# Four reorderings in a two-layer graph, mixer and experts kernel

### Which function is being tuned?

```python
# layer one
h  = relu(segment_sum(edge_weight * LN(x)[src], dst) @ W + b)      # messages
h += rmsnorm(linear_attention(rmsnorm(LN(x))) @ w_out + b_out)     # 4 heads of 32
x  = x + LN(x) + h                                                 # the stream
t  = LN(x); out = t
for e in range(8):                                                 # experts, top 2 of 8 by softmax
    out += combine[:, e:e+1] * (gelu(t @ w1[e] + b1[e]) @ w2[e] + b2[e])
x  = x + out
# layer two
f  = LN(x)
m  = f @ w1.T + segment_sum((f @ w3.T + b3)[src], dst) @ w2.T      # messages
y  = linear_no_attn(LN(f)) + f                                     # 8 heads of 32
y += gelu(LN(y) @ W1.T + b1) @ W2.T + b2                           # the mixer's hidden layer of 1024
x  = x + m + y
x  = x + slice_attention(LN(x))                                    # 8 heads, 64 slices
```

### What was edited?

VectorE's `indices` moves ahead of the first `block_stats`, `tables` and `vectors` one block earlier. `w_ready`, which builds the block weights of layer two when all their loads are there, leaves the end of `fold`'s stage for the first pass of `experts`, behind the first bias. In the experts the transposes of the finished, normed tile, their copy, their product and its sums move one slot later. In the mixer the transposes of `e_yb` move behind the hidden layer's second product, and so behind the slice transposes `f_cs`.

```diff
 # TensorE, experts
                 if prv:
                     t = 2 * prv[0] + prv[1]
-                    if e == 2:
+                    if e == 3:
                         pe.wait_ge(*t_fs.done(t + 1))
...
                         by_feature(6, XN[0:TK, t, :]).then_inc(t_T.s, 1)
-                    if e == 3:
+                    if e == 4:
                         pe.wait_ge(*t_Tc.done(t + 1))
                         two(bank(6, TK, 2 * D), t_fT, WA).then_inc(t_A.s, 1)
 # TensorE, mixer
-                if nxt:
-                    pe.wait_ge(*e_yh.done(n + 1))
-                    by_feature(0, e_yb[w]).then_inc(e_T.s, 1)
                 if c:
                     f_cs(b, *c)
                 if now:
...
                     ins.then_inc(e_y.s, 1)
+                if nxt:
+                    pe.wait_ge(*e_yh.done(n + 1))
+                    by_feature(0, e_yb[w]).then_inc(e_T.s, 1)
                 if c:
                     f_ct(*c)
 # ScalarE, experts
-                    if e == 2:
+                    if e == 3:
                         act.wait_ge(*t_T.done(t + 1))
                         copy(t_fT, blocks(6, 128, TK)).then_inc(t_Tc.s, 1)
 # VectorE
             for b in range(NB):
+                if b == 0:
+                    indices()
                 block_stats(b)
                 if b == 0:
-                    indices()
+                    tables()
                 if b:
                     block_bias(b - 1)
                 if b == 1:
-                    tables()
-                if b == 2:
                     vectors()
...
             fold(0, 1, 32 ** -0.5, range(G0 - FOLD_GROUPS, G0))
-            w_ready()
             dve.drain().then_inc(phase, 1)
             dve.wait_ge(*ended(2))
...
-                if e == 4:
+                if e == 5:
                     dve.wait_ge(*t_A.done(t + 1))
...
                 if nxt and e == 0:
                     m_early(e, *nxt)
+                    if not now:
+                        w_ready()
```

### What does the profiler show before the change?

The page is one execution under the profiler, slowest core; times in us unless marked ns, Lnnn a source line. Parts: engine busy times, 40 slices in busy tenths (PEclk is TensorE's granted clock), DMA queues, the critical chain, the costliest instruction groups (busy, mean ns, idle before and its releaser), DMA issues. The chain is left out here.

```text
span 1679.9 us, 27062 instructions
## 1 busy us (share of the span) xinstructions
PE 1464.0 (87%) x9314; PEld 1263.9 (75%) x9314; DVE 909.3 (54%) x3010; ACT 538.7 (32%) x1463; POOL 1159.5 (69%) x1024
## 2 busy tenths in 40 slices
PE   1777799999999999999969788789899998999769
PEld 0666798889898888888736676678787887888557
DVE  5554465666566565656459832345565555555512
ACT  2531343334243343334323310123333333333210
POOL 4674878778787878874067777588877787777140
PEclk9998999999999999999989997789999999999969
DMA  6733333333333333331034333233323332333102
GB/s 159 195 86 86 84 79 86 82 80 86 81 85 82 84 81 85 82 84 40 7 102 107 85 79 87 58 81 79 81 73 78 77 81 75 80 78 81 44 9 74
DMA packets 133763, 136.22 MB, mean 81 GB/s; under 512 B 81741, under 2 KB 107103, under 8 KB 133627
## 3 DMA queue, kind: packets, MB, share of 16 engines
q0 software_dynamic: 108800, 109.79, 25.8%
q1 hardware_dynamic: 23624, 23.74, 4.9%
q10 hardware_dynamic: 1202, 0.95, 0.3%
HBM read 123.89 MB, written 9.60 MB: 79 GB/s over the span
## 5 line engine op out<-in xcount | busy, mean ns | idle before, releaser
L655 POOL DMA_INDIRECT big<-table,src_i x425 | 517.3, 1217 | 155.3 <-issue 97.6
L655 POOL DMA_INDIRECT KQ<-table,src_i x425 | 524.7, 1235 | 133.3 <-issue 112.4
L749 PE MATMUL pb<-stg,big 128*128 128x125 f32 x2400 | 318.7, 280 | 0.5 <-ACT stg L1240 0.5
L749 PEld LDWEIGHTS pb<-stg,big 128*128 128x128 f32 x2400 | 296.5, 195 | 7.0 <-issue 1.4
L749 PEld LDWEIGHTS pb<-onehot,big 125*128 125x128 f32 x1700 | 210.0, 196 | 42.5 <-DMA big<-table,src_i 33.1
L749 PE MATMUL pb<-onehot,big 125*128 125x96 f32 x1700 | 218.7, 280 | 25.9 <-DMA big<-table,src_i 24.4
L1350 ACT ACTIVATE stg<-pb,vT 128x125 f32<-128x125 f32 x400 | 124.0, 362 | 286.5 <-PE pb L749 286.2
L749 PEld LDWEIGHTS pb<-onehot,KQ 125*128 125x128 f32 x1700 | 202.0, 192 | 14.2 <-issue 10.8
L749 PE MATMUL pb<-big,stg 128*125 128x256 f32 x800 | 208.4, 384 | 0.4 <-ACT stg L1350 0.4
L749 PE MATMUL pb<-onehot,KQ 125*128 125x96 f32 x1700 | 202.2, 274 | 1.2 <-issue 0.6
L1873 DVE SCALAR_TENSOR_TENSOR X<-pb,rt,X 125x256 f32<-125x256 f32 x200 | 95.9, 480 | 115.0 <-PE pb L749 114.9
(11 more groups left out here) (281 smaller groups left out, 1892.7 us busy)
## 6 DMA issues: line engine op xcount, KB each, us to landing
KQ<-table,src_i POOLq DMA_INDIRECT x425, 4.2
big<-table,src_i POOLq DMA_INDIRECT x425, 4.1
big<-in_L_ffn_w_dram SPq DMA_DIRECT2D x2, 2048.0 KB, 14.9
table<-tq SPq DMA_DIRECT2D x25, 125.0 KB
out_dram<-stg SPq DMA_DIRECT2D x25, 125.0 KB
X<-in_x_dram SPq DMA_DIRECT2D x5, 560.0 KB
table<-XN SPq DMA_DIRECT2D x5, 560.0 KB
stg<-in_L_mix_W_dram SPq DMA_DIRECT2D x2, 1024.0 KB, 6.4
```

Of the source, the lines that this page charges most:

```text
L655: nc.gpsimd.indirect_dma_start(out=rings[layer][i], out_offset=None, in_=table[layer], in_offset=bass.IndirectOffsetOnAxis(ap=src_i[:, c:c ...
L749: return pe.matmul(o, l, r, start=start, stop=stop, skip_group_check=True)
```

### How fast was the old version?

| What | Before |
|---|---|
| profiled execution, its own time | 1681.66 us |
| its span | 1679.9 us |
| TensorE matmul busy | 1464.0 us (87%) |
| VectorE busy | 909.3 us (54%) |
| ScalarE busy | 538.7 us (32%) |
| GpSimd busy | 1159.5 us (69%) |

### What was predicted before the run?

The prediction took TensorE to bound the kernel (1464.0 us busy of 1679.9). Start 4.5, block weights 3 and experts 10, less mixer 3.5, made 14 us gained: 1681.3 to 1667 us, range 1656 to 1678.

### What happened to the run time?

The edit cost 2.1% of the run time.

The changed kernel takes 1716.92 us (median, 1715.24 to 1720.16) against 1681.2 us: slower, ratio 1.0214, 95% interval 1.0186 to 1.0243. The profiled execution took 1720.16 us, its span is 1718.4 us.

What follows compares the result with a forecast made beforehand.

Steps and rivals of the forecast that it cites:

- 12 us of the 19.6 go, and some 2 us return: Experts: of TensorE's 19.6 us waiting for the finished tile's normed row, 12 go, 2 return as other waits; 10 us gained.
- The strongest way to the other side: GpSimd's queue sets when experts' normed rows come, mixer loses 0.4 us per tile, edge loads late: 1684 us; slower 0.05.
- The start: Edge table work fits into VectorE's idle time before the first block of statistics; about 4.5 us off the end.
- The block weights: TensorE does first output rows during its 6.82 us wait for VectorE; weight transposes still need the load; 3 us gained.
- The mixer: Slice transposes come first and still wait; two transposes then follow, 0.4 us in some ten of 25 tiles: 3 to 4 us lost.

### Why was the prediction wrong?

Of the 38.5 us between the profiled spans (1679.9 and 1718.4 us) the experts lost 30.8 and the output stage 7.7, the start and the block weights gave 5.5 back, and the rest lost 5.5.

**The main cause: 1.88 us of TensorE work per tile moved from ahead of a wait for GpSimd to behind it, into GpSimd's way.** In the experts, GpSimd makes a power (x to the -0.5, for a norm) for the new tile, fetches five chunks of edge rows (7.5 us) and makes a second power; only then can VectorE norm the new tile, which TensorE transposes in slot 4. Before, the finished tile's product (1.88 us) ran in slot 3, ahead of that wait, in time that TensorE had to pass anyway. Moved "one slot later", it stands in slot 4, and there the code has it behind the transposes that wait. So TensorE came to the wait earlier, waited 38.2 us in 23 of the tiles in place of 3.1 us in two, and then did the product in the time in which GpSimd waits for the next tile's first rows. GpSimd's wait for these rows grew by 22.2 us and its wait for the finished tile's variance by 8.0 us, and the stretch of the experts, from the first to the last finished tile, from 625.2 to 656.0 us. With the product put ahead of the transposes in slot 4, and nothing else altered, the stretch was 627.6 us and the kernel took 1683.1 us, beside 1716.9 us for the change and a ratio of 1.0009 to the kernel before. With the experts' three edits alone, on the kernel before, it took 1714.4 us.

Not all of this is waiting. In that stretch TensorE's idle time grew by about 22 us and its matmuls took 8.3 us longer, 610.3 us in place of 602.0. In five tiles the product itself, behind waits of about 3.95 us, took 2.56 to 3.62 us (before the change it took 1.88 us in all tiles but one, 2.58 there); the granted clock over it was 0.50 to 0.71 of full speed (0.50 is the lower of the two levels, 1.2 of 2.4 GHz). One of them, at 0.50, after the change:

```profile
785.06 0.68 PE L753 MATMUL pb<-ident,stg 125*128 125x125 f32 x2 [3.96 <-DVE stg L1510]
...
785.53 3.62 PE L749 MATMUL pb<-WA,fsx 128*125 128x512 f32 x4
```

**The step that failed: "12 us of the 19.6 go, and some 2 us return", 10 us gained in the experts.** The first term came: the wait for the finished tile's normed row shrank, in the stretch of the experts from 16.9 to 0.1 us. The second was mis-sized: the waits for the new tile's normed row, which were to return as some 2 us, grew by 35.1 us, from 3.1 to 38.2. I took a wait of the busiest engine (87%) for time on the path, and did not ask what GpSimd was doing at the time. It set the pace: in the kernel before, from 211 to 765 us, GpSimd waited for VectorE's rows only 13.4 us in 554, 0.59 us in 20 of 21 tiles; the rest were its fetches, the 0.3 us ahead of each, and its powers. So TensorE's wait for the finished row was time that it had to spare. It came in five tiles, and each time the power for this row stood behind fetches in GpSimd's program. One of them, before the change; TensorE had been idle since 425.49:

```profile
425.09 1.21 POOL L655 DMA_INDIRECT KQ<-table,src_i  x1 [0.30 <-issue]
426.60 1.21 POOL L655 DMA_INDIRECT KQ<-table,src_i  x1 [0.30 <-issue]
427.85 0.58 POOL L698 TENSOR_TENSOR LN<-st,neghalf 125x1 f32<-125x1 f32 x1
...
428.93 0.43 PE L753 MATMUL pb<-ident,XN 125*128 125x125 f32 x2 [3.44 <-DVE XN L1842]
```

With the product put ahead of the transposes the two waits were 13.3 us in place of 20.0, and the stretch was 2.4 us longer, not 7 shorter. This fits, but is weaker evidence, since a new wait of 4.1 us and matmuls 4.9 us longer stand against the 6.7 us.

**The strongest way to the other side, that GpSimd's queue sets when rows come, named the right engine** but priced it as waits that return one slot later (1684 us in all; it came to 1716.9). It missed that the product changes sides of the wait, which can be read from the order of the two blocks in TensorE's program.

**The start: right, a little smaller.** I expected 4.5 us from the edge tables in VectorE's idle time. VectorE began them at 11.87 us, after a wait for the edge loads, and the first keys' product came at 41.43 us in place of 44.88: 3.5 us there, and 4.3 us by the last keys. The first tile of the experts was finished 5.5 us earlier; a second trace of the unchanged kernel had it at 213.0 us in place of 210.9, so these gains are known to about 2 us. Timeline after the change:

```profile
11.87 0.81 DVE L1590 CAST KQ<-KQ 85x1250 f32<-85x1250 int32 x1 [9.36 <-DMA KQ<-in_edge_weight_dram]
...
16.40 1.72 DVE L1640 BATCH_NORM_STATS2 bs<-X 125x6 f32<-125x256 f32 x5
```

**The block weights: the gain of 3 us is not shown.** The first output rows came 8.3 us earlier (4.3 of that from the start). I expected that the weight transposes would still need the last load. They came 6.5 us earlier (145.29 in place of 151.78) and waited 1.61 us, though not for a load: VectorE went to the block weights without idle time, straight from the first bias. The first finished tile came 5.5 us earlier in all, so about 1.2 us are left of this part, less than the 2 us between two traces of one kernel. Timeline after the change:

```profile
140.76 1.21 PE L749 MATMUL pb<-M,KQ 128*125 128x256 f32 x2 [0.56 <-DVEq L1778]
...
144.12 0.41 DVE L1795 TENSOR_TENSOR stg<-pb,rows 125x256 f32<-125x256 f32 x1
...
144.46 0.68 DVE L1766 TENSOR_TENSOR XN<-mask,XN 128x128 f32<-128x128 f32 x3
...
145.29 3.43 PE L753 MATMUL pb<-ident,XN 128*128 128x128 f32 x15 [1.61 <-DVE XN L1766]
```

**The mixer: the waits changed places as forecast; the loss is not shown.** I expected that the wait for the hidden layer's normed row would become a wait for the slice logits, with 3 to 4 us lost. Between 1045 and 1620 us, which holds the mixer in both traces, the first fell from 25.6 to 3.3 us and the second rose from 9.5 to 28.2 us. TensorE's wait for fetched edge rows, which I had not counted, rose from 14.1 to 24.9 us there. The mixer took 477.2 us before and 479.3 us after; over all traces it took 470.0 to 477.2 us without this edit and 473.6 to 479.3 us with it, ranges that overlap, so a loss of a few microseconds is possible but not shown.

**The output stage: not foreseen.** Its 25 stores took 49.1 us from first to last in place of 41.4 in the profiled executions. The change of the experts isn't needed for it: the kernel with the experts undone had 49.0 us, and its whole time, 1681.7 us, kept nothing of the 5.7 us gained at the start. With the experts' edits alone it was 48.3 us, so no other part of the change is needed either. Whether it is a matter of chance or of what any edit does to the timing stays open.

On the fetches, the Trainium skill, "DMA: Bandwidth & Descriptors", section "SWDGE vs HWDGE vs iDMA", says that GpSimd's own cores compute the descriptors of a transfer that GpSimd issues. This trace agrees that such a fetch occupies GpSimd, with 1.24 us each, while its rows land 4.2 us after the issue.

### What carries over to other kernels?

Before moving a piece of work "a slot later", look at which wait it crosses: here the product cost nothing ahead of the wait, and behind it 24 products of 1.88 us cost 30.8 us. A wait of the busiest engine is worth taking away only if no other engine's chain fills the same time; look over one period of the loop for the engine that hardly waits for another's results (here GpSimd, 13.4 us in 554, although TensorE was busier), and ask whether the move makes it wait. An idle time that has been filled with fetches is not free to be emptied either: with five fetches moved from between GpSimd's two powers to behind the second, GpSimd idled 59.9 us in place of 7.3 there, and the experts took 682.3 us in place of 656.0.

### What did the runs show of the hardware?

The output stage, one store of 125 KB per tile from two buffers, was seen at two steady paces, 1.73 us a tile (TensorE's) and 2.09 us a tile. In the slow one a store took 3.6 us from the end of the sum to the release of its buffer, and once the stage was in it, it mostly stayed. In a trace with the experts' edits alone the first three sums came 1.73 us apart, the fourth waited for a store and came after 2.11 us, and the stage took 48.3 us; in the second trace of the kernel before, the fourth waited too, came after 1.78 us, and the stage took 41.4 us.
